# The attention's output projection as plain fp32 matmuls on the unsplit attention output and weight

## What was changed

The output weight is loaded plain into a tile of its own and is not split. The attention output is copied from PSUM once, plain, by ACT; the rounded copy and POOL's subtraction are gone. PE waits for that one copy, and does two plain fp32 matmuls of 128x128 by 128x256 per tile in place of six fp32r ones. The factor gather waits for one split fewer, and PE waits for the load of the output weight before its loop.

```diff
-        wout_hl = sb("wout_hl", [P, 2, KT, DIM], F32R)
+        wout = sb("wout", [P, KT, DIM])
...
-            sp.dma_start(raw_out.rearrange("p (k n) -> p k n", k=KT), w_out.rearrange("(k p) n -> p k n", p=P))\
+            sp.dma_start(wout[:], w_out.rearrange("(k p) n -> p k n", p=P))\
                 .then_inc(s_wout, 16)
...
-            sp.wait_ge(w_low, KT + 1)
+            sp.wait_ge(w_low, KT)
...
-            def split_o(n):
-                pool.wait_ge(o_used, n + 1)
-                if at(n, 1):
-                    pool.wait_ge(y_ready, n)
-                nc.gpsimd.tensor_tensor(oT_low, oT[:], oT_high.bitcast(F32), ALU.subtract).then_inc(o_low, 1)
...
-                copy(oT_high, o, ACT.Copy).then_inc(o_high, 1)
                 copy(oT[:], o, ACT.Copy).then_inc(o_used, 1)
...
-            act.wait_ge(s_wout, 16)
-            copy(wout_hl[:, 0].rearrange("p k n -> p (k n)"), raw_out, ACT.Copy).then_inc(w_high, 1)
...
-            dve.wait_ge(w_high, KT + 1)
-            nc.vector.tensor_tensor(wout_hl[:, 1].rearrange("p k n -> p (k n)"), raw_out,
-                                    wout_hl[:, 0].rearrange("p k n -> p (k n)").bitcast(F32), ALU.subtract).then_inc(w_low, 1)
...
             def output_projection(t):
-                pe.wait_ge(o_high, t + 1)
-                pe.wait_ge(o_low, t + 1)
+                pe.wait_ge(o_used, t + 1)
                 if at(t, 1):
                     pe.wait_ge(y_used, t)
                 for k in range(KT):
-                    last = split_product(b_y[:, 0:DIM], (oT_high[:, k, :], oT_low[:, k, :]),
-                                         (wout_hl[:, 0, k, :], wout_hl[:, 1, k, :]), first=(k == 0), last=(k == KT - 1))
+                    last = mm(b_y[:, 0:DIM], oT[:, k, :], wout[:, k, :], start=(k == 0), stop=(k == KT - 1))
                 last.then_inc(y_ready, 1)
...
             pe.wait_ge(factor_w_ready, 1)
-            pe.wait_ge(w_low, KT + 1)
+            pe.wait_ge(s_wout, 16)
```

More of the change, by code:

```diff
@@ L133, in build_program @@
         raw_qkv = raw[:, 0:KT * 3 * DIM]
-        raw_out = raw[:, KT * 3 * DIM:KT * 4 * DIM]
         split_store = sb("split_store", [P, 2 * FB * GROUP * P], F32R)
@@ L139, in build_program @@
         xT_high, xT_low = xo[:, 0:2], xo[:, 2:4]
-        oT_high, oT_low = (xo[:, i].rearrange("p (k n) -> p k n", k=KT) for i in (4, 5))
         hT_hl = split_store[:].rearrange("p (a f n) -> p a f n", a=2, f=FB)
@@ L184, in build_program @@
          state_ready, mid_ready, kT_psum, qT_psum, kT_ready, qT_ready, scores_ready,
-         scores_masked, o_ready, o_high, o_used, o_low, y_ready, y_used, stats1_ready) = (sem(n) for n in (
+         scores_masked, o_ready, o_used, y_ready, y_used, stats1_ready) = (sem(n) for n in (
              "qT_summed", "k_high", "k_low", "x_high", "x_low", "qk_ready", "v_ready", "qk_used", "v_used",
@@ L189, in build_program @@
              "qnorm_ready", "state_ready", "mid_ready", "kT_psum", "qT_psum",
-             "kT_ready", "qT_ready", "scores_ready", "scores_masked", "o_ready", "o_high", "o_used", "o_low",
+             "kT_ready", "qT_ready", "scores_ready", "scores_masked", "o_ready", "o_used",
              "y_ready", "y_used", "stats1_ready"))
@@ L338, in sum_q @@
                 nc.gpsimd.tensor_tensor(qT[:], qT_heads[:, :, 0, :], qT_heads[:, :, 1, :], ALU.add).then_inc(qT_summed, 1)
-            def split_o(n):
-                pool.wait_ge(o_used, n + 1)
-                if at(n, 1):
-                    pool.wait_ge(y_ready, n)
-                nc.gpsimd.tensor_tensor(oT_low, oT[:], oT_high.bitcast(F32), ALU.subtract).then_inc(o_low, 1)
             def step(t, parity, number):
-                if at(t, 1):
-                    split_o(t - 1)
                 sum_q(t)
@@ L367, in _ @@
             tile_loop(pool, step)
-            split_o(TILES - 1)
             pool.wait_ge(var1_ready, 1)
```

## The computation

```python
qkv = x @ w_qkv                                   # x is (8, 1024, 256)
q, k = elu(rope(q) * SCALE) + 1, elu(rope(k) * SCALE) + 1
def step(carry, (qt, kt, vt)):                    # over the 1024 tokens
    kv = kv + einsum('bhd,bhm->bhdm', kt, vt)
    ks = ks + kt
    out_t = einsum('bhd,bhdm->bhm', qt, kv) / maximum(einsum('bhd,bhd->bh', qt, ks), 1e-6)
attn = out @ w_out                                # w_out is (256, 256): the output projection
x = layernorm(x + attn)
x = layernorm(x + gelu(x @ W1) @ W2)
```

## Baseline

| | before |
|---|---|
| time, median of 3 | 1072.64 us (1071.56 to 1075.08) |
| span of the profiled execution | 1078.3 us |
| PE busy | 1046.5 us, 97% |
| PEld busy | 893.5 us, 83% |
| DVE busy | 708.7 us, 66% |
| ACT busy | 543.0 us, 50% |
| POOL busy | 296.0 us, 27% |
| PE, output projection, 128x256 records | x384, 56.5 us, 283 ns each |
| POOL, low part of the attention output (L346) | x64, 50.5 us, 789 ns each |
| PE idle before the output projection | 1.9 us in all, ended by POOL L346 |

### Profiler output for the unedited kernel

One profiled execution on the slowest core, in us unless ns is written; L12 is line 12 of the kernel. 1 busy time (PEld: TensorE's weight loads), 2 busy tenths in 40 slices (PEclk: granted clock), 3 DMA queues, 4 the chain that ended last, 5 costly groups with the idle time before them and its releaser, 6 DMA issues.

```text
span 1078.3 us, 31901 instructions
## 1 busy us (share of the span) xinstructions
PE 1046.5 (97%) x11848; PEld 893.5 (83%) x11848; DVE 708.7 (66%) x1760; ACT 543.0 (50%) x1294; POOL 296.0 (27%) x343
## 2 busy tenths in 40 slices
PE   4999999999999999999999999999999999999997
PEld 3788887888888878888787779989999888999986
DVE  5577777777777777777777566655555565565554
ACT  4455555555656556555555455544333444433342
POOL 3444444444444444444443400000000000000000
PEclk8799999999999999999999899999999999999999
DMA  6211010111101010011100698411111111111101
GB/s 176 51 36 29 29 29 30 29 29 29 29 29 29 29 29 29 29 29 29 29 19 2 166 223 220 106 47 39 39 58 39 39 39 58 39 39 58 39 21 40
DMA packets 35183, 56.38 MB, mean 52 GB/s; under 512 B 3668, under 2 KB 28628, under 8 KB 35156
## 3 DMA queue, kind: packets, MB, share of 16 engines
q1 hardware_dynamic: 35156, 56.02, 18.2%
HBM read 39.22 MB, written 8.39 MB: 44 GB/s over the span
## 4 chain that ended last, share of the span: by engine, by line
PE 50%; issue 45%; DVE 3%; DVEq 1%; DMA 0%; POOL 0%; ACT 0%; SPq 0%; POOLq 0%
PE psum L821 9%; PE psum L805 9%; PE psum L894 7%; PE psum L855 7%; PE psum L939 5%; PE psum L867 4%; PE psum L861 4%; PE psum L950 3%; DVE scores_sb L666 1%; DVE scratch L571 1%; DMA slot<-w_qkv 0%; DVEq L602 0%; DVE scratch L575 0%; DVE state_sb L588 0%; POOL rstd L376 0%
## 5 line engine op out<-in xcount | busy, mean ns | idle before, releaser
L805 PE MATMUL psum<-w_hl,split_store 128*128 128x256 f32 x1536 | 187.9, 284 | 0.0
L805 PEld LDWEIGHTS psum<-w_hl,split_store 128*128 128x128 f32 x1536 | 185.2, 192 | 0.1
L524 ACT ACTIVATE split_store<-psum 128x512 fp32r<-128x512 f32 x128 | 76.7, 599 | 209.4 <-PE psum L805 209.3
L805 PE MATMUL psum<-wqkv_hl,w_hl 128*128 128x512 f32 x768 | 181.8, 397 | 0.0
L805 PEld LDWEIGHTS psum<-wqkv_hl,w_hl 128*128 128x128 f32 x768 | 144.1, 189 | 32.6
L376 POOL TENSOR_TENSOR rstd<-var,exponent 128x4 f32<-128x4 f32 x16 | 16.1, 1007 | 448.5 <-DVE var L626 448.5
L821 PE MATMUL psum<-wqkv_hl,split_store 128*128 128x512 f32 x384 | 126.5, 440 | 9.8 <-DVE wqkv_hl L557 9.8
L775 DVE TENSOR_TENSOR split_store<-scratch,split_store 128x512 fp32r<-128x512 f32 x128 | 88.5, 691 | 67.9 <-ACT scratch L528 67.9
L666 DVE TENSOR_TENSOR scores_sb<-psum,const_sb 128x512 f32<-128x512 f32 x128 | 87.9, 687 | 45.7 <-PE psum L894 45.7
L432 ACT ACTIVATE kT<-psum 128x256 f32<-128x256 f32 x64 | 24.5, 383 | 163.2 <-PE psum L861 163.2
L894 PEld LDWEIGHTS psum<-qT_heads,kT 32*64 32x64 f32 x4096 | 75.9, 134 | 34.2 <-ACT qT_heads L440 21.1
(11 more groups left out here) (90 smaller groups left out, 1762.9 us busy)
## 6 DMA issues: line engine op xcount, KB each, us to landing
slot<-factors SPq DMA_DIRECT2D x64, 320.0 KB, 4.5
xT_in<-xT SPq DMA_DIRECT2D x64, 128.0 KB, 2.0
stream<-x SPq DMA_DIRECT2D x64, 128.0 KB, 2.1
scratch<-stream SPq DMA_DIRECT2D x16, 512.0 KB, 2.9
out<-stream SPq DMA_DIRECT2D x16, 512.0 KB, 2.9
slot<-w_qkv SPq DMA_DIRECT2D x2, 384.0 KB, 4.2
const_sb<-consts SPq DMA_DIRECT2D x1, 289.0 KB, 5.4
slot<-w_out SPq DMA_DIRECT2D x1, 256.0 KB, 5.5
```

Source lines behind the costliest of these rows:

```text
L524: copy(hT_hl[:, 0, f, :], bank[f % RING], ACT.Gelu_apprx_tanh)
L805: product = mm(to, left[a], right[b], start=start and first and i == 0, stop=(last and i == 2) or not start, skip_group_check=not start)
```

## Forecast, written ahead of the run

PE was taken to bound the attention phase. A longer output projection, 12 to 18 us over 64 tiles, less 2 to 4 us back, made 11 us more likeliest: 1084 us, with a range of 1075 to 1091 us.

## On the chip

Run time went up by 0.82%.

| | before | after |
|---|---|---|
| median | 1073.43 us (1071.56 to 1075.08, 4 runs) | 1081.93 us (1080.94 to 1085.39, 4 runs) |
| ratio to before | | 1.0082, 95% interval 1.0054 to 1.0111 |
| span of the profiled execution | 1078.3 us | 1079.1 us |
| POOL busy / ACT busy | 296.0 / 543.0 us | 244.8 / 524.6 us |

The change makes the kernel 8.5 us slower. POOL's work fell by 51 us and ACT's by 18 us, and almost none of it comes back in the time.

The account below looks back on a forecast made before the run.

Parts of the forecast that it names:

- That PE is the bound, and the work taken from ACT and POOL is off the path: Attention phase: PE busy 537.0 of 540 us; removing ACT's copy and POOL's subtraction gains at most PE's 1.9 us idle time.
- That a plain record costs by its columns, and twice: Output projection on PE: 128 plain fp32 columns cost about what 256 rounded ones do, read from the state update.
- Its 0.16 us per record: State update on PE: four plain records of 128 columns take 303.22 to 303.86 us, 0.16 us each.
- The size of a plain record: Output projection: four plain 256-column records take 1.0 to 1.1 us against 0.80, 0.19 to 0.28 us more per tile.
- What comes back: DVE's weight split, waits for POOL and sequence-end steps together give 2 to 4 us back against the longer projection.
- waits for POOL: Attention phase: PE's wait for the low part goes away, worth at most its 1.9 us of idle time.
- The weight's split on DVE at the start: Kernel start, ahead of the top-k weights: DVE's split of the output weight, 0.68 us, goes away.
- At the sequence ends: Seven steps where PE waits for DVE anyway; the wait takes up some of the longer projection.
- The way to the other side: Projection's plain records held by weight load: 0.64 us for 0.80, 10 us less, 1062 us; faster by over 0.3%: 0.08.
- the growth of the projection: Output projection on PE: 0.19 to 0.28 us more per tile, over 64 tiles 12 to 18 us.

## Review

### Why the prediction was right, and which of its terms were off

**The cause.** The kernel is 8.5 us slower (ratio 1.0082, 1.0054 to 1.0111) because the output projection holds PE, the bound of the attention phase, for 0.96 us per tile in place of 0.80: 64 x 0.16 = 10.2 us. Two plain fp32 matmuls run as four records that start 0.217 us apart, 0.87 us; six rounded ones start 0.118 us apart, 0.71 us; the change to the next group adds 0.09 us to both. With the plain matmuls alone, and all the work of ACT and POOL and the weight's split kept, the kernel took 1080.06 us in the run with a mean granted clock of 0.994, and the kernel before 1069.85 us at the same clock: 10.2 us. The ratio of that kernel was 1.0108 (1.0034 to 1.0183).

**That PE is the bound, and the work taken from ACT and POOL is off the path: right.** The forecast counted only PE's longer projection, and nothing for the missing copy and subtraction but one wait. POOL lost 51 us of work and ACT 18. With that work removed alone, and the six rounded matmuls kept, PE's projection stayed at 0.80 us, a normal step took 8.75 us against 8.73, a step at a sequence end 9.31 us against 9.30, and the ratio was 0.9969 (0.9940 to 0.9998).

**That a plain record costs by its columns, and twice: right.** With half the columns, and as many records and weight loads, the projection fell from 0.96 to 0.54 us. Four rounded records of 256 columns took 0.56 us. So 128 plain columns cost about what 256 rounded ones do, as the prediction read it from the state update, whose four plain records of 128 columns hold PE for 0.64 us. Its 0.16 us per record holds the change of group: after the first, these records start 0.11 us apart.

This bears out the Trainium skill in part: its page "TensorE: Matmul & The Clock Gate", section "Back-to-back issue gap", spaces isolated matmuls of N columns by N/2.4 + 2.5 ns at full clock, which for 512 columns is 216 ns; the plain record of 256 columns measured 217 ns, as though it streamed 512. The section gives about 131 ns for 512 columns in a stream of weight loads and matmuls; here, where each record has its own weight load, rounded records of 512 columns started 230 ns apart, so the measurement decides. For 256 columns the formula gives 109 ns, and the rounded record measured 118, which decides there too. The page "FP8 and Floating Point Precision", section "TensorE Precision Notes", says that true fp32 takes four passes through the array. The trace agrees in the total: two records with the time of two passes each. Counting passes alone, an estimate by both pages, eight against six at 109 ns would have cost 218 ns per tile; 160 were measured, since the rounded records are spaced wider than the formula has them.

**The size of a plain record: too large.** The prediction let four plain records of 256 columns cost what four rounded ones of 512 do. It had two of those at 0.57 us, with one change of group, and took 1.0 to 1.1 us for four, or 0.19 to 0.28 us more than the six rounded ones and 12 to 18 us in all (1.0 to 1.1 less 0.80 is 0.20 to 0.30 us, or 13 to 19). Measured was 0.96 us, 0.16 us more, 10 us. Twice 0.57 is 1.14 us and counts the change of group twice, so the upper end still held part of the second one. The stand-in was also dearer than what it stood for. In the kernel before, the second of the two rounded records starts 0.34 us after the first (305.84 us), and the next group starts 0.23 us after the second (306.41 us):

```profile
306.18 0.39 PE L821 MATMUL psum<-wqkv_hl,split_store 128*128 128x512 f32 x1
```

With 0.23 us for each of four records and 0.11 us for one change that would be 1.03 us; the plain records are spaced by 0.217 us and pay 0.09.

**What comes back: 2 to 4 us predicted, about 2 found, and both of its measurable terms too large.** The "waits for POOL", 1.9 us, were one wait at the very end of the attention phase, where no other work separates the last attention output from its projection; it fell from 1.95 to 0.50 us, 1.45 us back. The weight's split on DVE at the start, 0.68 us long, gave back only 0.39 us: from PE's first matmul to the small one that spreads the top-k weights took 6.71 us before (9.76 to 16.47) and 6.32 us after (8.77 to 15.09). DVE's scaling of the top-k weights started 0.60 us sooner after that first matmul (4.49 us in place of 5.09), but took 1.28 us in place of 1.06; why it took longer is open. At the sequence ends PE waits for DVE, 0.40 us before and 0.35 after, and the step there grew by 0.12 us (9.30 to 9.42) and not by 0.16: 0.3 us for seven. The sum by these parts is 10.2 - 1.45 - 0.39 - 0.3 = 8.1 us against 8.5 measured. The normal steps, from one projection's start to the next, grew by 0.17 us on average (8.73 to 8.90), 0.01 to 0.02 more than the projection did, which over some 55 of them would add up to 0.8 us.

**The forecast.** 1084 us, 1075 to 1091, with 0.84 for slower: the time was 1081.9. It came out inside the range and 2 us under the likeliest value, in part by luck: the growth of the projection was put at 12 to 18 us and was 10, and what comes back was put at 2 to 4 us and was 2, so the two errors partly cancelled. The way to the other side, a record held by its weight load at 0.16 us, didn't happen; a plain record of 256 columns takes 0.217 us.

### What to carry to other kernels

Count TensorE's work in columns streamed, not in instructions. In this kernel a plain fp32 matmul costs nearly what four rounded ones of the same columns would (0.43 us for its two records against 0.118 us each), so three products of rounded halves are cheaper on a bound PE, as long as the engines that make the halves have time to spare. Work taken from an engine off the path gives back only where the pipeline runs dry: here once, at its end, for 1.45 us of the 50 that POOL was relieved of. And read a difference of under 1% from equal pieces of two traces or from runs of equal granted clock, not from the two profiled spans.

### What the runs showed of the hardware that was not expected

The profiled execution of the kernel before ran TensorE at 1.2 GHz from about 24 to 41 us, with PE busy all the time from 30 to 40 us (10.00 of 10 us), and reached its first output projection 8 us later than the changed kernel did. Of these, 1.0 us lies ahead of PE's first matmul (9.76 and 8.77 us) and 0.4 us is the weight's split; the rest is the clock. With the two later stretches in that execution it hid most of the 8.5 us of the change: spans of 1078.3 and 1079.1 us. Between runs the mean granted clock varied too, and the time went with it: the same kernel before took 1069.85 us at 0.994, 1072.34 and 1075.06 us at 0.990 and 1080.20 us at 0.983. Inside the attention loop of the six traces, from 50 to 550 us, the half-clock stretches fell into steps at sequence ends only, right after PE had waited for DVE: two such steps in the kernel before (wait of 0.41 us, steps of 10.8 us for 9.3), two in the kernel with four rounded matmuls (0.64 us) and two with half the columns (0.67 us). Most such waits brought none, and with the wait at 0.35 us, in the changed kernel and with the plain matmuls alone, none was seen in one trace each. Whether the wait brings the stretch on is not shown.

The step at a sequence end, where PE waits for DVE, doesn't get shorter when the projection does: it took 9.30 us with the projection at 0.80 us, and 9.31 us at 0.56 and at 0.54 (at full clock), while the wait grew from 0.40 to 0.64 and 0.67 us. With the projection at 0.96 us it took 9.42 us.
